# A three-head attention kernel: one clamp per block on GpSimd

## Chip, cores and metric

One NeuronCore of one Trainium2 chip. The metric is the device time of one launch in microseconds (us), the median of several runs. The profile comes from one further execution.

## What is computed

The reference runs two graph layers over N = 2048 nodes with 128 features each. What matters here is the first one's attention, with the same matrix `adj` for nodes and edges:

```python
att = jnp.where(edge_adj > 0, e_plus[None, :], NEG_INF)
att = jnp.where(edge_adj < 0, e_minus[None, :], att)
att = jax.nn.softmax(att, axis=1)
return att * edge_adj @ hW          # one head of three, summed over heads
```

Two GRU cells follow (one fed by `adj @ x`, one by the attention), then a normalisation, then a second layer `A_norm @ h` with a degree-normalised `adj`, and a last normalisation.

## The kernel before

The program has a front part (sign masks, scores, softmax denominators as logarithms, the first GRU cell), a loop over 64 blocks that forms the attention weights and multiplies them, and a tail (the second layer's matrix products and the last normalisation). A flag computed on the chip picks the path `fast()`; only that path runs here.

**The loop.** The target columns are cut into NC = 4 chunks of 512, the sources into NB = 16 tiles of 128, so block b stands for chunk c = b // 16 and tile j = b % 16. For each block the three heads have a tile of 128 x 512 fp32 in `weights`, which has ESLOT = 4 slots; block b uses slot b % 4. The steps of a block are:

1. Clamp, once per head: `max(lse_row + row_depth, 0)`, from the row `lse_row` and a per-partition scalar. VectorE does it in `depths(b)` (L1336, a `tensor_scalar` with add and max), ScalarE in `other_depths(b)` (L814, Relu with a bias). Both wait until product b - 4 has left the slot (`block_done`).
2. `block_exp(b)`, ScalarE, L821: exp(-x) over all three heads, 128 x 1536.
3. `weigh(b)`, VectorE, L1350: multiplied by the block of `adj` in `ring`, 128 x 1536, two SBUF inputs.
4. `product(b)`, TensorE, L1895: three fp32 matrix products of 512 columns, recorded as six instructions.

`clamp_heads(b)` splits step 1: in chunk 0 VectorE has two heads and ScalarE one; in chunks 1 to 3 VectorE has one and ScalarE two. That makes 80 clamps on VectorE and 112 on ScalarE.

**Order on the queues**, written out by hand. ScalarE: exp of block b + 1, clamps of block b + 2, then whatever is due beside it: row sums of `adj` (L744, six in chunk 0), the read of the accumulated chunk (`support`, L839), gate reads (L772), the tanh of the second GRU cell (`candidate`, L843), a scaled bias (L863). VectorE: weigh b, clamps of b + 2, then in chunks 1 to 3 the work of the previous chunk's GRU cell: `node_gated` at j = 7, `node_mixed` at j = 9 (L1233 to L1240 and L1392, L1394, six operations in a chain that begins with a wait for the tanh), `node_rows` at j = 13 (L1247 to L1284), and `norm_factors`, `projected` (L1402) and `keep` at j = 0, 2 and 4 of chunks 2 and 3. TensorE: the product of block b, the cell's matrix products between, and in chunk 3 sixteen products of the second layer (L1936).

**GpSimd** has little to do in `fast()`: for chunks 1 to 3 it zeroes the diagonal in four 128 x 128 squares of `ring` (`square_diagonal`, L633) once their load has landed, and it raises eight columns to the power -1/2 (`power`, L642) once `node_rows` has them ready; VectorE's `norm_factors` waits for that. VectorE waits for the diagonal ahead of blocks 20, 40 and 60.

Of the kernel before, what the change touches and what calls it, by code (L numbers as in the profile page):

```python
# [9 lines left out]
HEADS = 3  # L10
NB = N // P
RING = 4
SLOTS = 2 * RING
BANK = 512
NC = N // BANK
TPC = BANK // P
BPG = N // BANK
# [7 lines left out]
ESLOT = 4  # L25
# [19 lines left out]
ALU = mybir.AluOpType  # L45
# [8 lines left out]
def need(eng, sem, value):  # L54

    if isinstance(value, int) and value <= 0:
        return
    eng.wait_ge(sem, value)
# [70 lines left out]
def position(j):  # L129

    return TPC * (j % TPC) + j // TPC
# [47 lines left out]
    return HEADS - 1 if j % 3 else HEADS - 2  # L179


def clamp_heads(b):

    if b < NB:
        return HEADS - 1
    return 1


def row(ap):
# [4 lines left out]
def build(nc, t):  # L194
    with ExitStack() as ctx:
# [36 lines left out]
        row_depth = sb("neg_depth", [P, NB * HEADS])  # L232
# [39 lines left out]
        def at(first, words):  # L272
            return arena[:, first:first + words]

        per_block = HEADS * BANK
        weights = at(0, ESLOT * per_block).rearrange("p (s h c) -> p s h c", s=ESLOT, h=HEADS)
# [15 lines left out]
        def early(first, words):  # L292
# [10 lines left out]
        lse_row = at(6144, 2 * per_block).rearrange("p (s h c) -> p s h c", s=2, h=HEADS)  # L303
# [43 lines left out]
            level_split unsat_ready dens_ready den_mm log_step log_exp lse_mm lse_ready lse_stored lse_in0 lse_in1 diag_rows_in0 diag_rows_in1  # L347
            even_read odd_read
            spread_mm nscore_ready scaled minus_mm minus_out minus_stored minus_in0 minus_in1
            prep mask_ready rowsum_done paused plus_scored minus_step scored exp_done rden_ready nmin_ready  # L350
            group_ready diag_built bcast_mm bcast_out depth other_depth minus_depth exp_block
            minus_block minus_weight weighted block_done
            acc_done acc_read s_mm s_evac gate_sum gate_ready const_ready
# [3 lines left out]
        S = {n: sem(n) for n in names}  # L357
        loads = [S[f"load{k}"] for k in range(SLOTS)]
        lse_in = [S["lse_in0"], S["lse_in1"]]
# [22 lines left out]
        def block_of(b):  # L382

            return b // NB, b % NB
# [233 lines left out]
        @block.gpsimd  # L618
        def _(pool):

            nc.gpsimd.memset(minus_half[:, :], -0.5).then_inc(S["const_ready"], 1)
            nc.gpsimd.memset(top_bias[:, :], TOP).then_inc(S["const_ready"], 1)
            nc.gpsimd.memset(terms[:, :, :, :], 0.0).then_inc(S["const_ready"], 1)
            pool.wait_ge(S["consts_in"], 16 * len(const_loads))
            nc.gpsimd.tensor_copy(count_sel[:, :], den_sel[:, 1, :]).then_inc(S["count_ready"], 1)
            pool.wait_ge(S["offdiag_in"], 16)
            pool.wait_ge(S["const_ready"], 3)

            def square_diagonal(slot, g):

                for b in range(BPG):
                    d = ring[:, slot, b * BANK + b * P:b * BANK + (b + 1) * P]
                    last = nc.gpsimd.tensor_tensor(d, d, offdiag[:, :], ALU.mult)  # L633
                return last

            pool.wait_ge(loads[RING], 32)
            square_diagonal(RING, 0).then_inc(S["diag_ready"], 1)

            def power(c):

                pool.wait_ge(S["powers_ready"], c + 1)
                nc.gpsimd.tensor_tensor(powers[:, :], powers[:, :], minus_half[:, :], ALU.pow).then_inc(S["pow_done"], 1)  # L642

            def final_powers(pieces):
                for n, (first, last) in enumerate(pieces):
                    pool.wait_ge(S["fin_var"], n + 1)
                    nc.gpsimd.tensor_tensor(rstd2[:, first:last], var2[:, first:last], minus_half[:, 0:last - first],
                                            ALU.pow).then_inc(S["pow2_done"], 1)

            def fast():  # L650
                for c in range(1, NC):
                    pool.wait_ge(loads[RING + c], 16 * (c + 2))
                    square_diagonal(RING + c, c).then_inc(S["diag_ready"], 1)
                    power(c - 1)
                power(NC - 1)
                final_powers(GROUPS)

            def general():
                def diagonals(c, values, sem_ready, count, spread, tiles=slice(0, TPC)):

                    n = tiles.stop - tiles.start
                    pool.wait_ge(sem_ready, count)
                    need(pool, S["bcast_mm"], spread)
                    nc.gpsimd.tensor_tensor(
                        spread_src[:, :, tiles, :],
                        ident[:, :].unsqueeze(1).unsqueeze(1).broadcast_to([P, HEADS, n, P]),
                        values[:, :, tiles].unsqueeze(3).broadcast_to([P, HEADS, n, P]),
                        ALU.mult).then_inc(S["diag_built"], 1)

                def group(c, g):  # L670

                    slot = ASLOT + g % 2
                    pool.wait_ge(loads[slot], 32 * c + 16 * (FIRST_TILES + g // 2 + 1))
                    if g != c:
                        need(pool, S["group_ready"], NC * c + g)
                        nc.gpsimd.memset(no_diagonal[:, :], 0.0).then_inc(S["group_ready"], 1)
                    else:
                        square_diagonal(slot, g).then_inc(S["group_ready"], 1)

                def keep(c):  # L680

                    pool.wait_ge(S["x1_done"], TPC * c + TPC)
                    nc.gpsimd.tensor_copy(x1[:, TPC * c:TPC * (c + 1), :], x1s[:, :, :]).then_inc(S["x1_kept"], 1)

                def body(c):
                    diagonals(c, rden, S["rden_ready"], c + 1, 2 * HEADS * c + HEADS)
                    for g in range(1, NC):
                        group(c, g)
                    if c < NC - 1:
                        diagonals(c + 1, nmin_set, S["nmin_ready"], TPC + c + 1, 2 * HEADS * c + 2 * HEADS)  # L690
                    if c:
                        power(c - 1)
                    if c < NC - 1:
                        group(c + 1, 0)
                    if c:
                        keep(c - 1)
                pool.wait_ge(S["late_in"], 16 * len(late_loads))
                group(0, 0)
                for k in range(TPC):
                    diagonals(0, nmin_set, S["nmin_ready"], k + 1, 0, slice(k, k + 1))  # L700
                for c in range(NC):
                    body(c)
                power(NC - 1)
                keep(NC - 1)
                final_powers([(TPC * c, TPC * (c + 1)) for c in range(NC)])

            with pool.If(flagged(pool) > 0):
                general()
            with pool.Else():
                fast()  # L710

        @block.scalar
        def _(act):
# [81 lines left out]
            def fast():  # L795
# [10 lines left out]
                def other_depths(b):  # L806

                    c, j = block_of(b)
                    if j == 0:
                        act.wait_ge(lse_in[c % 2], 16 * (c // 2 + 1))  # L810
                    need(act, S["block_done"], b - ESLOT + 1)
                    for h in range(clamp_heads(b), HEADS):
                        column = HEADS * position(j) + h
                        last = nc.scalar.activation(weights[:, j % ESLOT, h, :], lse_row[:, c % 2, h, :], ACT.Relu,  # L814
                                                    bias=row_depth[:, column:column + 1])
                    last.then_inc(S["other_depth"], 1)

                def block_exp(b):
                    act.wait_ge(S["depth"], b + 1)
                    act.wait_ge(S["other_depth"], b + 1)  # L820
                    nc.scalar.activation(weights[:, b % ESLOT, :, :], weights[:, b % ESLOT, :, :], ACT.Exp,  # L821
                                         scale=-1.0).then_inc(S["exp_block"], 1)
# [61 lines left out]
                for b in range(NB * NC):  # L884
                    c, j = block_of(b)
# [26 lines left out]
                for n, (first, last) in enumerate(PIECES):  # L912
                    c = first // TPC
# [174 lines left out]
        def _(dve):  # L1088
# [238 lines left out]
            def fast():  # L1327
                def depths(b):

                    c, j = block_of(b)  # L1330
                    if j == 0:
                        dve.wait_ge(lse_in[c % 2], 16 * (c // 2 + 1))
                    need(dve, S["block_done"], b - ESLOT + 1)
                    for h in range(clamp_heads(b)):
                        column = HEADS * position(j) + h
                        last = V.tensor_scalar(weights[:, j % ESLOT, h, :], lse_row[:, c % 2, h, :],  # L1336
                                               row_depth[:, column:column + 1], 0.0, ALU.add, ALU.max)
                    last.then_inc(S["depth"], 1)
# [114 lines left out]
                for b in range(NB * NC):  # L1453
                    c, j = block_of(b)
# [17 lines left out]
                c = NC - 1  # L1472
# [716 lines left out]
```

## Time and profile before

| | |
|---|---|
| median of 3 runs | 417.05 us (415.21 to 418.23) |
| the profiled execution, its own time | 417.83 us |
| its span, first to last instruction | 416.0 us |
| TensorE products busy | 376.3 us (90%) |
| ScalarE busy | 275.6 us (66%) |
| VectorE busy | 253.2 us (61%) |
| GpSimd busy | 27.4 us (7%), 31 instructions |

PE is TensorE, ACT ScalarE, DVE VectorE, POOL GpSimd. Busy shares are means over the whole span; the loop runs from 137 to 355 us. Busy time of TensorE is modelled, so the start-to-start spacing of its instructions is what counts. An instruction's duration overlaps the next one's by some 0.1 us on VectorE and ScalarE, so what a step costs its engine is also read from start to start.

### The profile page before, as it was taken

To read this page: it belongs to the slowest core of one execution; us is meant where nothing else is said; L and a number is where in the kernel's file an instruction comes from. 1 tells how busy PE (TensorE), PEld (TensorE's weight loads), DVE (VectorE), ACT (ScalarE), POOL (GpSimd) and SP (SyncE) were. 2 spreads that over 40 slices of the span, in tenths; PEclk is the share of its full clock that TensorE was granted. 3 is DMA by queue.
4 is the path that set the end of the run, shared out by engine and by line. 5 is a ranking of instruction groups with operands and counts; after the bars stand their busy time and mean duration, and the time that the engine had idled before them with its cause. 6 is when DMAs were issued, how large, how long until landed. Compare 5 with 4: busy or idle time off the path is not lost.

```text
span 416.0 us, 3603 instructions
## 1 busy us (share of the span) xinstructions
PE 376.3 (90%) x1196; PEld 163.8 (39%) x1196; DVE 253.2 (61%) x477; ACT 275.6 (66%) x333; POOL 27.4 (7%) x31
## 2 busy tenths in 40 slices
PE   3999999997993799999978999969999999999990
PEld 1443333443441344333434444424444444444440
DVE  0515444052267998967677979798696666185054
ACT  1577555269647999999977899968997562311015
POOL 1000000100000000300000600002100002001011
PEclk9999999999998699999996999989999999999996
DMA  8999069998808544222550582313302327663003
GB/s 268 374 424 415 17 236 352 403 407 351 373 2 291 199 165 152 103 83 94 202 202 0 204 302 101 101 26 101 102 0 91 111 102 296 220 239 154 0 0 101
DMA packets 24765, 76.61 MB, mean 184 GB/s; under 512 B 2929, under 2 KB 9250, under 8 KB 18466
## 3 DMA queue, kind: packets, MB, share of 16 engines
q1 hardware_dynamic: 23586, 75.87, 48.9%
q10 hardware_dynamic: 1152, 0.43, 0.5%
q8 instruction: 11, 0.18, 0.2%
q14 instruction: 16, 0.13, 0.1%
HBM read 75.22 MB, written 1.07 MB: 183 GB/s over the span
## 4 chain that ended last, share of the span: by engine, by line
PE 60%; ACT 21%; DVE 9%; issue 7%; DMA 2%; SPq 0%; ACTq 0%; DVEq 0%
PE ps L1895 16%; PE ps L1936 13%; PE ps L1753 11%; ACT arena L821 8%; ACT arena L814 8%; PE ps L1808 3%; PE ps L1777 3%; PE ps L1866 3%; DVE arena L1350 2%; PE ps L1910 2%; PE ps L1829 2%; PE ps L1831 2%; DMA xT<-in_xT 2%; PE ps L1760 1%; PE ps L1912 1%
## 5 line engine op out<-in xcount | busy, mean ns | idle before, releaser
L1895 PE MATMUL ps<-arena 128*128 128x512 f32 x384 | 178.1, 614 | 17.1 <-DVE arena L1350 16.9
L1350 DVE TENSOR_TENSOR arena<-arena,ring 128x1536 f32<-128x1536 f32 x64 | 112.6, 1760 | 11.1 <-ACT arena L821 11.1
L1895 PEld LDWEIGHTS ps<-arena 128*128 128x128 f32 x384 | 73.9, 196 | 113.2 <-issue 94.7
L821 ACT ACTIVATE arena<-arena 128x1536 f32<-128x1536 f32 x64 | 94.5, 1478 | 18.2 <-DVE arena L1336 15.8
L814 ACT ACTIVATE arena<-arena,neg_depth 128x512 f32<-128x512 f32 x112 | 74.8, 709 | 9.4 <-PE ps L1895 9.2
L1936 PE MATMUL ps<-ring,supT 128*128 128x512 f32 x128 | 57.9, 592 | 0.0
L1336 DVE TENSOR_SCALAR arena<-arena,neg_depth 128x512 f32<-128x512 f32 x80 | 37.8, 490 | 17.4 <-PE ps L1895 17.3
L1753 PE MATMUL ps<-ring,x_nat 128*128 128x512 f32 x96 | 45.1, 608 | 0.0
L734 ACT ACTIVATE arena<-ring 128x2048 fp8e4<-128x2048 f32 x16 | 30.2, 1907 | 15.8 <-DVE ring L1127 15.8
L1130 DVE TENSOR_SCALAR arena<-ring 128x2048 bf16<-128x2048 f32 x16 | 19.6, 1227 | 29.7 <-PE ps L1764 29.6
L1936 PEld LDWEIGHTS ps<-ring,supT 128*128 128x128 f32 x128 | 23.8, 190 | 27.3 <-issue 27.3
L744 ACT ACTIVATE arena<-ring 128x2048 bf16<-128x2048 f32 x16 | 30.4, 1901 | 4.1 <-DMA ring<-in_adj 3.6
L1753 PEld LDWEIGHTS ps<-ring,x_nat 128*128 128x128 f32 x96 | 17.1, 189 | 22.0 <-issue 21.7
L642 POOL TENSOR_TENSOR powers<-powers,minus_half 128x8 f32<-128x8 f32 x4 | 10.9, 2718 | 182.4 <-DVE powers L1284 182.4
L633 POOL TENSOR_TENSOR ring<-ring,offdiag 128x128 f32<-128x128 f32 x16 | 11.0, 720 | 160.6 <-DMA ring<-in_adjT 160.6
L915 ACT ACTIVATE arena<-ps 128x512 f32<-128x512 f32 (+1 forms) x5 | 2.5, 511 | 24.0 <-PE ps L1936 24.0
L1486 DVE SCALAR_TENSOR_TENSOR arena<-ps,r_all,nsT 128x128 f32<-128x128 f32 x16 | 4.6, 343 | 16.6 <-PE ps L1854 16.6
L1808 PE MATMUL ps<-ring,x_nat 128*128 128x512 f32 x32 | 14.6, 601 | 0.0
L1910 PE MATMUL ps<-arena,wih 128*128 128x512 f32 x24 | 12.6, 608 | 1.6 <-ACT g_h L772 1.6
L1866 PE MATMUL ps<-arena,supT 128*32 128x512 fp8e4 x192 | 10.9, 379 | 2.6 <-issue 2.6
L1402 DVE SCALAR_TENSOR_TENSOR supT<-ps,scale_chunk,x1s 128x128 f32<-128x128 f32 x16 | 4.5, 343 | 14.5 <-ACT x1s L863 14.5
L1777 PE MATMUL ps<-gatW,xT 128*128 128x384 f32 x32 | 13.3, 554 | 0.0
(156 smaller groups left out, 269.0 us busy)
## 6 DMA issues: line engine op xcount, KB each, us to landing
ring<-in_adjT SPq DMA_DIRECT2D x48, 1024.0 KB, 5.8
ring<-in_adj SPq DMA_DIRECT2D x16, 1024.0 KB, 8.2
arena<-lse_rows SPq DMA_DIRECT2D x4, 768.0 KB, 6.3
xT<-in_xT SPq DMA_DIRECT2D x1, 1024.0 KB, 6.6
arena<-in_diag_row SPq DMA_DIRECT2D x4, 256.0 KB, 5.2
x_nat<-in_x SPq DMA_DIRECT2D x1, 768.0 KB, 14.9
out<-arena SPq DMA_DIRECT2D x1, 512.0 KB, 3.3
x_nat<-in_x SPq DMA_DIRECT2D x1, 256.0 KB, 9.6
```

Source lines behind the costliest of these rows:

```text
L734: nc.scalar.activation(sign[:, jb, :], ring[:, row_slot(jb), :], ACT.Sign, saturate=False).then_inc(S["sign_ready"], 1)
L744: return nc.scalar.activation(out, ring[:, slot, :], ACT.Copy, accum_out=rowsum[:, bass.ds(i, 1)])
L814: last = nc.scalar.activation(weights[:, j % ESLOT, h, :], lse_row[:, c % 2, h, :], ACT.Relu, bias=row_depth[:, column:column + 1])
L821: nc.scalar.activation(weights[:, b % ESLOT, :, :], weights[:, b % ESLOT, :, :], ACT.Exp, scale=-1.0).then_inc(S["exp_block"], 1)
L1336: last = V.tensor_scalar(weights[:, j % ESLOT, h, :], lse_row[:, c % 2, h, :], row_depth[:, column:column + 1], 0.0, ALU.add, ALU.max)
L1350: V.tensor_tensor(weights[:, e, :, :], weights[:, e, :, :], adj_block.unsqueeze(1).broadcast_to([P, HEADS, BANK]), ALU.mult).then_inc(S["w ...
L1753: mm(ps[:, c, :], x_nat[:, jb, :], ring[:, row_slot(jb), c * BANK:(c + 1) * BANK], start=jb == 0, stop=jb == NB - 1, skip_group_check=True)
L1777: mm(bank, xT[:, j * P:(j + 1) * P], gatW[:, :, :].rearrange("p h f -> p (h f)"), start=True, stop=True).then_inc(S["gat_mm"], 1)
L1808: last = mm(ps[:, 0, :], x_nat[:, j, :], ring[:, RING + g, b * BANK:(b + 1) * BANK], start=j == 0, stop=j == NB - 1, skip_group_check=True)
L1866: last = mm(ps[STRIP * c:STRIP * (c + 1), LEVEL_BANK, :], terms[:, s, position(b), :], sign[:, b, c * BANK:(c + 1) * BANK], start=b == 0 a ...
L1895: last = mm(ps[:, acc_bank(c), :], gat_x[:, j, h, :], weights[:, j % ESLOT, h, :], start=j == 0 and h == 0, stop=j == NB - 1 and h == HEAD ...
L1936: return mm(ps[:, CONV_BANKS[c], :], gmat[:, jb, :], ring[:, slot, c * BANK:(c + 1) * BANK], start=jb == 0, stop=stop, skip_group_check=True)
```

## The change

One head per engine in all 64 blocks: head 0 on VectorE, head 1 on GpSimd, head 2 on ScalarE. GpSimd runs `pool_clamp(b)`, a `tensor_scalar` with add and max on 128 x 512 fp32, with the same wait on the slot; `block_exp(b)` waits for it too, through a new semaphore `pool_depth`. GpSimd's other work is put between its clamps: the diagonals of chunk c = 1, 2, 3 behind the clamps of block 14, 34 and 54, the powers behind the clamps of block 31, 47 and 63.

```diff
@@ -179,11 +179,7 @@
     return HEADS - 1 if j % 3 else HEADS - 2
 
 
-def clamp_heads(b):
-
-    if b < NB:
-        return HEADS - 1
-    return 1
+VECTOR_HEAD, POOL_HEAD, SCALAR_HEAD = range(HEADS)
 
 
 def row(ap):
@@ -347,7 +343,7 @@
-            prep mask_ready rowsum_done paused plus_scored minus_step scored exp_done rden_ready nmin_ready
+            prep mask_ready rowsum_done paused plus_scored minus_step scored exp_done pool_depth rden_ready nmin_ready
@@ -648,10 +644,26 @@
                                             ALU.pow).then_inc(S["pow2_done"], 1)
 
             def fast():
-                for c in range(1, NC):
-                    pool.wait_ge(loads[RING + c], 16 * (c + 2))
-                    square_diagonal(RING + c, c).then_inc(S["diag_ready"], 1)
-                    power(c - 1)
+                def pool_clamp(b):
+
+                    c, j = block_of(b)
+                    if j == 0:
+                        pool.wait_ge(lse_in[c % 2], 16 * (c // 2 + 1))
+                    need(pool, S["block_done"], b - ESLOT + 1)
+                    column = HEADS * position(j) + POOL_HEAD
+                    nc.gpsimd.tensor_scalar(weights[:, j % ESLOT, POOL_HEAD, :], lse_row[:, c % 2, POOL_HEAD, :],
+                                            row_depth[:, column:column + 1], 0.0, ALU.add,
+                                            ALU.max).then_inc(S["pool_depth"], 1)
+
+                pool.wait_ge(S["bound"], 3)
+                for b in range(NB * NC):
+                    pool_clamp(b)
+                    for c in range(1, NC):
+                        if b == NB * (c - 1) + BPG * (c + 1) + 6:
+                            pool.wait_ge(loads[RING + c], 16 * (c + 2))
+                            square_diagonal(RING + c, c).then_inc(S["diag_ready"], 1)
+                    if b % NB == NB - 1 and b >= NB:
+                        power(b // NB - 1)
                 power(NC - 1)
                 final_powers(GROUPS)
@@ -809,7 +821,7 @@
                     if j == 0:
                         act.wait_ge(lse_in[c % 2], 16 * (c // 2 + 1))
                     need(act, S["block_done"], b - ESLOT + 1)
-                    for h in range(clamp_heads(b), HEADS):
+                    for h in [SCALAR_HEAD]:
                         column = HEADS * position(j) + h
                         last = nc.scalar.activation(weights[:, j % ESLOT, h, :], lse_row[:, c % 2, h, :], ACT.Relu,
                                                     bias=row_depth[:, column:column + 1])
@@ -817,6 +829,7 @@
 
                 def block_exp(b):
                     act.wait_ge(S["depth"], b + 1)
+                    act.wait_ge(S["pool_depth"], b + 1)
                     act.wait_ge(S["other_depth"], b + 1)
                     nc.scalar.activation(weights[:, b % ESLOT, :, :], weights[:, b % ESLOT, :, :], ACT.Exp,
                                          scale=-1.0).then_inc(S["exp_block"], 1)
@@ -1331,7 +1344,7 @@
                     if j == 0:
                         dve.wait_ge(lse_in[c % 2], 16 * (c // 2 + 1))
                     need(dve, S["block_done"], b - ESLOT + 1)
-                    for h in range(clamp_heads(b)):
+                    for h in [VECTOR_HEAD]:
                         column = HEADS * position(j) + h
                         last = V.tensor_scalar(weights[:, j % ESLOT, h, :], lse_row[:, c % 2, h, :],
                                                row_depth[:, column:column + 1], 0.0, ALU.add, ALU.max)
```

## Rows read from the trace of the kernel before

**Rows 1.** Groups by line, whole span: busy us, mean ns, then idle before with releaser

```profile
L1895 PE MATMUL ps<-arena 128*128 128x512 f32 x384 | 178.1, 614 | 17.1 <-DVE arena L1350 16.9
L814 ACT ACTIVATE arena<-arena,neg_depth 128x512 f32<-128x512 f32 x112 | 74.8, 709 | 9.4 <-PE ps L1895 9.2
L1336 DVE TENSOR_SCALAR arena<-arena,neg_depth 128x512 f32<-128x512 f32 x80 | 37.8, 490 | 17.4 <-PE ps L1895 17.3
```

**Rows 2.** Busy time by stretch: part of chunk 1, and chunk 3

```profile
core 0: us, PE busy (x) PEld busy (x) DVE busy (x) ACT busy (x) POOL busy (x), PEclk, DMA share, GB/s
219.00:231.00 12.00, 11.48 (x24) 5.16 (x25) 9.70 (x23) 9.94 (x11) 0.00 (x0) 0.76 0.12 41
287.90:355.00 67.10, 66.77 (x165) 30.01 (x165) 47.50 (x79) 46.55 (x56) 5.97 (x6) 1.00 0.31 118
```

**Rows 3.** Timeline of TensorE: start us, us, instruction, merged count, [idle before <-releaser]

```profile
153.20 26.64 PE L1895 MATMUL ps<-arena 128*128 128x512 f32 x60
180.48 8.45 PE L1895 MATMUL ps<-arena 128*128 128x512 f32 x18 [0.65 <-DVE arena L1350]
...
197.57 1.13 PE L1910 MATMUL ps<-arena,wih 128*128 128x512 f32 x2 [0.92 <-ACT g_h L772]
...
219.52 5.41 PE L1895 MATMUL ps<-arena 128*128 128x512 f32 x6 [3.66 <-DVE arena L1350]
...
274.75 4.37 PE L1895 MATMUL ps<-arena 128*128 128x512 f32 x6 [3.65 <-DVE arena L1350]
```

**Rows 4.** Timeline of ScalarE: first two blocks of chunk 0, then chunk 1

```profile
152.72 1.48 ACT L821 ACTIVATE arena<-arena 128x1536 f32<-128x1536 f32 x1
...
154.91 1.48 ACT L821 ACTIVATE arena<-arena 128x1536 f32<-128x1536 f32 x1
...
179.95 1.48 ACT L821 ACTIVATE arena<-arena 128x1536 f32<-128x1536 f32 x1
181.34 1.32 ACT L814 ACTIVATE arena<-arena,neg_depth 128x512 f32<-128x512 f32 x2
182.75 1.48 ACT L821 ACTIVATE arena<-arena 128x1536 f32<-128x1536 f32 x1
```

**Rows 5.** Timeline of VectorE: three waits for ScalarE in chunks 1 and 2

```profile
184.27 1.76 DVE L1350 TENSOR_TENSOR arena<-arena,ring 128x1536 f32<-128x1536 f32 x1 [0.57 <-ACT arena L821]
...
213.46 0.69 DVE L1233 TENSOR_TENSOR g_i<-xT,g_h 128x512 f32<-128x512 f32 x1 [1.92 <-ACT g_h L843]
...
246.25 1.12 DVE L1402 SCALAR_TENSOR_TENSOR supT<-ps,scale_chunk,x1s 128x128 f32<-128x128 f32 x4 [2.83 <-ACT x1s L863]
```

**Rows 6.** Timeline of GpSimd: a fill, then products and powers beside the loop

```profile
0.82 1.38 POOL L623 MEMSET supT<- 128x1536 bf16 x1
...
231.65 3.08 POOL L642 TENSOR_TENSOR powers<-powers,minus_half 128x8 f32<-128x8 f32 x1 [61.85 <-DVE powers L1284]
234.69 4.04 POOL L633 TENSOR_TENSOR ring<-ring,offdiag 128x128 f32<-128x128 f32 x4
...
298.17 1.70 POOL L633 TENSOR_TENSOR ring<-ring,offdiag 128x128 f32<-128x128 f32 x4 [9.08 <-DMA ring<-in_adjT]
376.17 1.64 POOL L642 TENSOR_TENSOR powers<-powers,minus_half 128x8 f32<-128x8 f32 x1 [26.32 <-DVE powers L1284]
```

**Rows 7.** Timeline of VectorE in the same stretch, 231 to 239 us

```profile
231.48 1.75 DVE L1350 TENSOR_TENSOR arena<-arena,ring 128x1536 f32<-128x1536 f32 x1
233.15 0.48 DVE L1336 TENSOR_SCALAR arena<-arena,neg_depth 128x512 f32<-128x512 f32 x1
233.54 1.75 DVE L1350 TENSOR_TENSOR arena<-arena,ring 128x1536 f32<-128x1536 f32 x1
235.21 0.68 DVE L1336 TENSOR_SCALAR arena<-arena,neg_depth 128x512 f32<-128x512 f32 x1
235.81 2.01 DVE L1350 TENSOR_TENSOR arena<-arena,ring 128x1536 f32<-128x1536 f32 x1
237.75 0.68 DVE L1336 TENSOR_SCALAR arena<-arena,neg_depth 128x512 f32<-128x512 f32 x1
```


## Prediction

> **What bounds the kernel now.** I read the groups by line first, then the timelines of TensorE, ScalarE, VectorE and GpSimd through the loop, and last the busy time of three stretches. The groups [rows 1] show what the change touches: 112 clamps of 709 ns on ScalarE and 80 of 490 ns on VectorE. They also show how little TensorE idles ahead of its products, 17.1 us in all over 64 blocks, its start included.
>
> The timeline of TensorE [rows 3] shows the rate it can keep. Sixty instructions, ten blocks of chunk 0, take 26.64 us without a gap, so a block costs TensorE 2.66 us. In chunk 1 three blocks take 8.45 us, 2.82 each, behind a gap of 0.65: there something else sets the pace. ScalarE's timeline [rows 4] names it. In chunk 0 an exp follows the last after 154.91 - 152.72 = 2.19 us; in chunk 1, with two clamps between, after 182.75 - 179.95 = 2.80. VectorE in chunk 1 waits for that exp, 0.57 us ahead of a `weigh` [rows 5]. So in plain blocks of chunks 1 to 3 ScalarE sets the pace at 2.80, with TensorE close behind at 2.66. Where the cell's or the second layer's products are added, TensorE sets it: in chunk 3 it is busy for 66.77 of 67.10 us [rows 2].
>
> Two larger gaps of TensorE, 3.66 and 3.65 us [rows 3], come from `node_mixed`: VectorE waits 1.92 us for the tanh [rows 5], works through its chain, and only then weighs the next block. After the first of them a block takes 5.41 us, after the second 4.37; the granted clock of the first of these stretches is 0.76 [rows 2], so part of it ran at 1.2 instead of 2.4 GHz.
>
> **What is removed.** ScalarE loses 48 clamps, 0.61 us of spacing each (2.80 - 2.19), and stops setting the pace in chunks 1 to 3. What this can give back is what TensorE waits now in ScalarE's stretches [rows 3]: 0.65, then 8.45 - 3 x 2.66 = 0.47, then 0.92 ahead of the gate product, together 2.0 us in chunk 1. In chunk 2 and 3 a `projected` wait of 2.83 us for ScalarE [rows 5] lies in the same place, but VectorE's lead hides it from TensorE, so I take nothing there. VectorE loses 16 clamps in chunk 0, 233.54 - 233.15 = 0.39 us of spacing each [rows 7], 6.2 us in all. TensorE is continuous in chunk 0, so this gives nothing by itself; it makes room.
>
> **What is added: 64 clamps on GpSimd, and what they do to VectorE.** No row shows a `tensor_scalar` on GpSimd. Its own time hardly matters, as it has 2.7 us per block. What matters is that the two engines hold each other up. Four squares of 128 x 128 take GpSimd 1.70 us at 298 us, where VectorE stands still, but 4.04 us at 235 us, beside `weigh` and clamps. A power takes 1.64 us alone at 376 us and 3.08 at 232 us [rows 6], ending at 234.73, 1.5 us behind the `weigh` beside it (231.48 + 1.75, [rows 7]). VectorE pays as well [rows 7]: undisturbed, a clamp's spacing is 0.39 us and a `weigh`'s 235.21 - 233.54 = 1.67; while the squares run they are 235.81 - 235.21 = 0.60 and 237.75 - 235.81 = 1.94. One GpSimd operation slips in between two of VectorE's and costs VectorE 0.21 to 0.27 us, mean 0.24. Call this the hold.
>
> The Trainium skill (SBUF — State Buffer, Who interferes with whom) says that VectorE's faster `tensor_scalar` and its operations with two SBUF inputs share a port with GpSimd under an exclusive lock, and that the second to come is blocked for the whole instruction; the rows agree, with 0.21 to 0.27 us per operation.
>
> The hold of the new clamp is the unknown, bounded by two rows. The square reads 2 x 128 elements per partition and holds 0.24 us: 0.94 ns for each operand read. The clamp reads 512, so 0.48 us if reads set it; the fill [rows 6], 1536 elements in 1.38 us or 0.90 ns each, would make it 0.46. If the square's price is per output element, 1.88 ns, the clamp holds 0.96 us. The lower end is nearest in kind, one tensor read and one written, but two arithmetic steps on the way may cost something: I take 0.55 us and keep 0.46 and 0.96 for the range.
>
> The Trainium skill (GPSIMD Engine Reference, 4.1 Engine selection) calls one-input operations roughly line-rate; at the hold of 0.46 us which that is closest to, the sum below would be 0.8 us lower. No run here shows it yet.
>
> With 0.55 us, a plain block costs VectorE 1.67 + 0.39 + 0.55 = 2.61 us, just under TensorE's 2.66, so in plain blocks the hold is covered by TensorE (uncovered it would be 64 x 0.55 = 35 us). It is not covered where VectorE's chain alone feeds a waiting TensorE, and where GpSimd's own queue is late:
>
> 1. `node_mixed` and `node_rows` in chunks 1 and 2, four places. Products finish while the chain runs, which frees slots and lets GpSimd clamp into the chain. One hold each: 4 x 0.55 = +2.2 us. In chunk 3 TensorE has second-layer products to do meanwhile: nothing.
> 2. The power ahead of the clamp of block 32, and of block 48. It ends at 231.65 + 3.08 = 234.73 [rows 6]; the clamp then gets the port behind the `weigh` that ends at 235.21 [rows 7], and with 0.55 and some 0.2 to start is done near 235.95. The exp (1.48) then ends at 237.45, where VectorE with its own holds would be ready near 236.7 (231.48 + 2 x 2.61): +0.7 us each, +1.5 for two.
> 3. The four squares behind block 14 and 34, 4.04 us each time, hold up the next clamp. A clamp's slot is free about 3 us before its exp wants it, as VectorE still has a block (2.61) and a clamp (0.39) to do; 4.04 - 3.0 leaves about +1 us each, +2.0. Behind block 54 TensorE has work: nothing. What the squares cost VectorE they cost already.
> 4. The extra wait of ScalarE on the new semaphore: nothing, as it has 2.61 - 2.19 = 0.4 us per block to spare. Behind it are queued the clamp of the next block, gate reads and the tanh. The tanh comes earlier by the clamp that is gone (0.61) and later by a hold (0.55): nothing.
>
> 5. Ahead of the loop GpSimd clamps blocks 0 to 3 as soon as `lse_row` has landed. VectorE has one clamp less before the first exp (-0.39) and takes one hold (+0.55): nothing.
>
> Queues of SP: its loads wait for `block_done` and shift with it; nothing is moved past them.
>
> Sum against the profiled execution's own 417.83 us: -2.0 + 2.2 + 1.5 + 2.0 = +3.7, so 421.5. That execution lies 0.8 above the median of 417.05; for the median, 417.05 + 3.7 = 420.8, rounded to **421 us**, 1% slower. With the hold at 0.46 the three items are 0.4, 0.2 and 0.2 less: 420.0.
>
> **Rivals.**
> *The hold sets the pace (slower).* At 0.96 us a plain block costs VectorE 3.02 us, 0.36 over TensorE. It decides from a hold of 0.60 (2.66 - 2.06) on. Over the 16 blocks of chunk 0, some 20 of chunks 1 and 2 without cell products and 4 of chunk 3 this is 40 x 0.36 = 14.4; item 1 becomes 4 x 0.96 = 3.8, items 2 and 3 grow by two times 0.41 each, to 2.3 and 2.8; the 2.0 of ScalarE are not had. Together +23.3: 440 us at the upper end of the price, 432 halfway (hold 0.78: 40 x 0.18 = 7.2, items 3.1, 2.0 and 2.5, together +14.8). For it: the unknown arithmetic on GpSimd. Against: the fill's 0.90 ns. The Trainium skill (Perfetto Trace Analysis, Optimizing Scalar/DVE Operations) warns that moving work between VectorE and GpSimd might not help, as they share a read port; the rows bear out the sharing, not yet the size.
> *ScalarE's relief wins (faster).* If holds fall into VectorE's waits and the chain of `node_mixed` gets its tanh 0.6 us earlier, TensorE's gaps of 3.66 and 3.65 shrink and its clock may stay up: the slow blocks behind them cost 5.41 - 2.66 = 2.75 and 4.37 - 2.66 = 1.71 us too much. All of it is -2.0 - 1.2 - 4.5 = -7.7, 409 us. For it: TensorE falls to the slower level only after the long gap. Against: each gap also takes in a hold, and 3 us of gap stay.
> *GpSimd's own queue fails to keep up.* If a clamp took over 2.6 us on GpSimd itself, all 64 would set the pace; a 128-element square alone takes 0.4, so this needs six times that for four times the elements. At 3.0 us per block it would be +22, 439 us.
>
> **Chances.** The forecast's case (hold 0.46 to 0.65, queues as summed) 0.6, with a range of its own of 416 to 425; slower by the hold 0.2; faster 0.15; GpSimd's queue 0.05. About 1%, 4.2 us, is what a measurement of this kernel can tell from no change, and the forecast sits at that edge: of its 0.6 I give 0.35 to within 1% and 0.25 to slower. So faster 0.15, same 0.35, slower 0.5. The range reaches to the middle of the faster case and the middle of the hold's case and somewhat beyond: 412 to 435.
>
> **What would show it.** The spacing of VectorE's `weigh` to its clamp and on, in plain blocks: 2.06 + hold. An exp spacing set by VectorE or TensorE instead of 2.80. GpSimd's clamps lengthened to the end of the `weigh` beside them. Exps of blocks 32 and 48 waiting for GpSimd, and those behind the squares. TensorE's gaps after the chains, near 4.2 instead of 3.66. The forecast is wrong if the hold lies outside 0.46 to 0.65, if holds land in waits, or if the slow stretch of the clock vanishes.

## The result and the profile after

The changed kernel takes 433.65 us (432.83 to 434.09 in four runs) against 416.78 for the kernel before in the same comparison: a ratio of 1.040, 95% interval 1.036 to 1.045. That is 16.9 us slower, inside the forecast's range and four and a half times the forecast's own sum of +3.7. Its profiled span is 431.8 us, 15.8 more than before.

Groups of instructions by line, changed kernel, whole span, with the idle time ahead of each and what ended it:

```profile
L654 POOL TENSOR_SCALAR arena<-arena,neg_depth 128x512 f32<-128x512 f32 x64 | 167.7, 2630 | 98.6 <-DMA arena<-lse_rows 53.8
L1908 PE MATMUL ps<-arena 128*128 128x512 f32 x384 | 182.2, 625 | 27.5 <-DVE arena L1363 27.5
L834 ACT ACTIVATE arena<-arena 128x1536 f32<-128x1536 f32 x64 | 94.7, 1481 | 69.1 <-POOL arena L654 49.2
L1349 DVE TENSOR_SCALAR arena<-arena,neg_depth 128x512 f32<-128x512 f32 x64 | 41.1, 644 | 10.2 <-PE ps L1908 10.2
L826 ACT ACTIVATE arena<-arena,neg_depth 128x512 f32<-128x512 f32 x64 | 45.3, 709 | 2.7 <-PE ps L1908 2.7
```

The clamps stand at 64 each, as the change says. The first row is the surprise: one clamp takes GpSimd 2.63 us on average. The third says what comes of it: ScalarE's exp waits 49.2 us for GpSimd. TensorE idles 27.5 us ahead of its products instead of 17.1 [rows 1].

One line's instructions, changed kernel, min/median/max in ns: GpSimd's clamp, VectorE's clamp and VectorE's `weigh`:

```profile
L654 POOL TENSOR_SCALAR arena<-arena,neg_depth x64: 1988/2335/5701, 130.1 to 358.9; 128x512 f32<-128x512 f32 x64
L1349 DVE TENSOR_SCALAR arena<-arena,neg_depth x64: 473/486/917, 134.8 to 358.8; 128x512 f32<-128x512 f32 x64
L1363 DVE TENSOR_TENSOR arena<-arena,ring x64: 1743/1753/2186, 137.0 to 364.0; 128x1536 f32<-128x1536 f32 x64
```

VectorE's two operations are longer by at most 917 - 473 = 0.44 and 2186 - 1743 = 0.44 us: that is the hold, just under the lower bound of 0.46. So the hold is as short as the forecast could have hoped, and the clamp itself is long.

Timeline of TensorE, changed kernel, the places that answer to [rows 3]:

```profile
138.91 15.84 PE L1908 MATMUL ps<-arena 128*128 128x512 f32 x30 [8.87 <-DVE arena L1363]
...
184.15 7.99 PE L1908 MATMUL ps<-arena 128*128 128x512 f32 x18 [0.25 <-DVE arena L1363]
...
204.86 13.04 PE L1908 MATMUL ps<-arena 128*128 128x512 f32 x30
222.71 4.54 PE L1908 MATMUL ps<-arena 128*128 128x512 f32 x6 [4.82 <-DVE arena L1363]
...
243.50 4.47 PE L1908 MATMUL ps<-arena 128*128 128x512 f32 x6 [2.25 <-DVE arena L1363]
247.80 1.05 PE L1937 MATMUL ps<-l1c,x1T 128*128 128x128 f32 x8
...
285.60 5.49 PE L1908 MATMUL ps<-arena 128*128 128x512 f32 x6 [5.83 <-DVE arena L1363]
...
307.44 4.54 PE L1908 MATMUL ps<-arena 128*128 128x512 f32 x6 [2.25 <-DVE arena L1363]
311.81 1.05 PE L1937 MATMUL ps<-l1c,x1T 128*128 128x128 f32 x8
```

The same places in the kernel before, from its timeline of TensorE: the end of the plain blocks of chunk 1, blocks 30 to 32, and the product of the cell (L1924):

```profile
202.82 13.04 PE L1895 MATMUL ps<-arena 128*128 128x512 f32 x30
...
233.28 7.99 PE L1895 MATMUL ps<-arena 128*128 128x512 f32 x18 [0.19 <-DVE arena L1350]
241.11 1.05 PE L1924 MATMUL ps<-l1c,x1T 128*128 128x128 f32 x8
...
295.48 1.05 PE L1924 MATMUL ps<-l1c,x1T 128*128 128x128 f32 x8
```

Set side by side, the time goes in steps. The loop begins 1.6 us later (138.91 against 137.29). Of that, 1.3 arise ahead of GpSimd's first clamp; the run with the rebalanced split below, whose front part is that of the kernel before, has 1.7 at the same place, so these 1.3 are not put down to the clamps. Blocks 15 to 17, at 180.48 before, start 3.7 later; block 26, at 219.52 before, 3.2 later: chunk 1 up to here gains a little. Then the product at 241.11 is 6.7 late, block 42 (274.75 before) 10.9, and the product at 295.48 is 16.3 late. From there TensorE's own work sets the pace and nothing more is lost. So some 9.0 us arise at the two turns of a chunk (3.2 to 6.7, and 10.9 to 16.3), 4.2 between them, and the rest in chunk 0 and ahead of the loop.

The turns are not all waiting. TensorE waits 2.25 us ahead of block 32 and again ahead of block 48, where the kernel before goes through without a gap. The block behind that wait then lasts 4.30 and 4.37 us from start to start, where blocks 30 to 32 of the kernel before take 2.61 each. Busy time by stretch shows why (the granted clock is the number ahead of the last two): 0.61 for block 32 of the changed kernel, so part of it ran at 1.2 instead of 2.4 GHz, and 1.00 for these blocks before. The first line is of the changed kernel, the second of the kernel before:

```profile
243.45:247.80 4.35, 4.30 (x6) 1.89 (x7) 4.21 (x8) 3.37 (x5) 4.35 (x4) 0.61 1.05 413
225.00:241.00 16.00, 15.81 (x40) 6.96 (x39) 14.87 (x33) 13.98 (x16) 7.08 (x5) 1.00 0.42 143
```

The chain of the work that ended last shows a turn, changed kernel, 227 to 253 us (start, us, what):

```profile
227.35 5.88 POOL arena L654 x2
233.22 0.94 issue
...
234.20 3.10 POOL powers L638
237.30 8.00 POOL arena L654 x3
245.30 4.69 POOL ring L629 x4
249.99 1.99 POOL arena L654
...
252.05 0.07 ACT arena L834
```

For 25 us the chain hardly leaves GpSimd: two clamps, the power, three clamps, the four squares and one more clamp, one behind the other. The only pause is the 0.94 us ahead of the power, whose operands come from VectorE. ScalarE's exps of that stretch start when a clamp ends (its timeline):

```profile
240.10 1.49 ACT L834 ACTIVATE arena<-arena 128x1536 f32<-128x1536 f32 x1 [4.46 <-POOL arena L654]
...
252.05 1.48 ACT L834 ACTIVATE arena<-arena 128x1536 f32<-128x1536 f32 x1 [4.08 <-POOL arena L654]
```

### The profile page after: what moved, and what is told of

Its sections match the earlier page's. It is cut to its first block, busy times and chain, and to the rows that moved or that the text cites. A ratio compares the mean times of both kernels' runs of the same rounds, so it can differ in the third digit from the quotient of the medians.

```text
span 431.8 us, 3610 instructions
## 1 busy us (share of the span) xinstructions
PE 380.4 (88%) x1196; PEld 165.3 (38%) x1196; DVE 262.4 (61%) x461; ACT 246.7 (57%) x285; POOL 196.3 (45%) x95
## 4 chain that ended last, share of the span: by engine, by line
PE 64%; POOL 13%; ACT 8%; DVE 7%; issue 5%; DMA 2%; SPq 0%; ACTq 0%; DVEq 0%; POOLq 0%
PE ps L1908 21%; PE ps L1949 13%; POOL arena L654 11%; PE ps L1766 10%; PE ps L1821 3%; PE ps L1790 3%; ACT arena L834 3%; PE ps L1879 3%; PE ps L1923 2%; DVE arena L1363 2%; PE ps L1842 2%; PE ps L1925 2%; PE ps L1844 2%; DMA xT<-in_xT 2%; ACT arena L826 2%
## 5 line engine op out<-in xcount | busy, mean ns | idle before, releaser
L654 POOL TENSOR_SCALAR arena<-arena,neg_depth 128x512 f32<-128x512 f32 x64 | 167.7, 2630 | 98.6 <-DMA arena<-lse_rows 53.8
L1908 PE MATMUL ps<-arena 128*128 128x512 f32 x384 | 182.2, 625 | 27.5 <-DVE arena L1363 27.5
L834 ACT ACTIVATE arena<-arena 128x1536 f32<-128x1536 f32 x64 | 94.7, 1481 | 69.1 <-POOL arena L654 49.2
L1363 DVE TENSOR_TENSOR arena<-arena,ring 128x1536 f32<-128x1536 f32 x64 | 114.5, 1790 | 23.7 <-ACT arena L834 23.3
L1908 PEld LDWEIGHTS ps<-arena 128*128 128x128 f32 x384 | 75.0, 199 | 126.6 <-issue 94.6
L1349 DVE TENSOR_SCALAR arena<-arena,neg_depth 128x512 f32<-128x512 f32 x64 | 41.1, 644 | 10.2 <-PE ps L1908 10.2
L826 ACT ACTIVATE arena<-arena,neg_depth 128x512 f32<-128x512 f32 x64 | 45.3, 709 | 2.7 <-PE ps L1908 2.7
L629 POOL TENSOR_TENSOR ring<-ring,offdiag 128x128 f32<-128x128 f32 x16 | 12.3, 799 | 60.7 <-DMA ring<-in_adjT 60.7
L746 ACT ACTIVATE arena<-ring 128x2048 fp8e4<-128x2048 f32 x16 | 30.2, 1908 | 15.8 <-DVE ring L1140 15.8
L1766 PEld LDWEIGHTS ps<-ring,x_nat 128*128 128x128 f32 x96 | 17.1, 189 | 22.0 <-issue 21.7
L638 POOL TENSOR_TENSOR powers<-powers,minus_half 128x8 f32<-128x8 f32 x4 | 10.9, 2732 | 29.6 <-DVE powers L1297 29.6
L643 POOL TENSOR_TENSOR arena<-arena,minus_half 128x4 f32<-128x4 f32 (+1 forms) x3 | 3.7, 1217 | 29.7 <-DVE arena L1297 29.7
L1499 DVE SCALAR_TENSOR_TENSOR arena<-ps,r_all,nsT 128x128 f32<-128x128 f32 x16 | 4.6, 345 | 16.3 <-PE ps L1867 16.3
```

The source lines that it names most:

```text
L654: nc.gpsimd.tensor_scalar(weights[:, j % ESLOT, POOL_HEAD, :], lse_row[:, c % 2, POOL_HEAD, :], row_depth[:, column:column + 1], 0.0, ALU.add,
L746: nc.scalar.activation(sign[:, jb, :], ring[:, row_slot(jb), :], ACT.Sign, saturate=False).then_inc(S["sign_ready"], 1)
L1363: V.tensor_tensor(weights[:, e, :, :], weights[:, e, :, :], adj_block.unsqueeze(1).broadcast_to([P, HEADS, BANK]), ALU.mult).then_inc(S["w ...
L1766: mm(ps[:, c, :], x_nat[:, jb, :], ring[:, row_slot(jb), c * BANK:(c + 1) * BANK], start=jb == 0, stop=jb == NB - 1, skip_group_check=True)
L1908: last = mm(ps[:, acc_bank(c), :], gat_x[:, j, h, :], weights[:, j % ESLOT, h, :], start=j == 0 and h == 0, stop=j == NB - 1 and h == HEAD ...
```

## Experiments

The diffs are shortened: long expressions stand as short names, and some comments stand for lines left out. Two theories. *Own time*: a clamp takes GpSimd 2.0 us and more, so it comes late, and the power and the squares behind it make it later. *Hold*: what counts is the 0.44 us that each clamp takes from VectorE.

**The price of the operation alone.** Six operations at the head of GpSimd's queue:

```diff
+            src, dst = g_i[:, 0, :], g_i[:, 1, :]
+            nc.gpsimd.memset(src, 1.0)
+            nc.gpsimd.tensor_scalar(dst, src, src[:, 0:1], 0.0, ALU.add, ALU.max)
+            nc.gpsimd.tensor_scalar(dst[:, 0:256], src[:, 0:256], src[:, 0:1], 0.0, ALU.add, ALU.max)
+            nc.gpsimd.tensor_scalar(dst, src, 2.0, 0.0, ALU.add, ALU.max)
+            nc.gpsimd.tensor_scalar(dst, src, 2.0, None, ALU.max)
+            nc.gpsimd.tensor_copy(dst, src)
+            nc.gpsimd.tensor_tensor(dst, src, src, ALU.mult)      # each waits for the one ahead
```

> The kernel before, with six operations put at the head of GpSimd's queue, where VectorE and the loop are not running, each waiting for the last: the clamp on 512 columns, the clamp on 256, the clamp with a constant in place of the per-partition scalar, one step (max with a constant) on 512, a copy of 512, a product of two inputs of 512. Theory 'own time' (the clamp is slow inside GpSimd): the clamp takes 2.0 us here too, 256 columns about half, and the time falls with the number of arithmetic steps (one step 1.2, copy 0.6). Theory 'hold' (the clamp is short and is stretched by VectorE's port): the clamp takes 0.6 to 1.0 us here. The kernel's time stays at 417 by both.

Timeline of GpSimd in that run, in the order of the diff:

```profile
0.82 0.53 POOL L624 MEMSET g_i<- 128x512 f32 x1
1.45 2.00 POOL L626 TENSOR_SCALAR g_i<-g_i 128x512 f32<-128x512 f32 x1
3.55 1.14 POOL L628 TENSOR_SCALAR g_i<-g_i 128x256 f32<-128x256 f32 x1
4.78 1.92 POOL L631 TENSOR_SCALAR g_i<-g_i 128x512 f32<-128x512 f32 x1
6.78 1.50 POOL L633 TENSOR_SCALAR g_i<-g_i 128x512 f32<-128x512 f32 x1
8.34 0.61 POOL L635 COPY g_i<-g_i 128x512 f32<-128x512 f32 x1
9.04 1.04 POOL L637 TENSOR_TENSOR g_i<-g_i 128x512 f32<-128x512 f32 x1
```

The clamp takes 2.00 us with nothing beside it. From 256 to 512 columns it grows by 0.86 us, 3.4 ns a column; the second step costs 0.42 (1.92 against 1.50), the per-partition scalar 0.08. A copy of the same tile takes 0.61, and a product of the tile with itself, two inputs, 1.04, half of the clamp. The run's time, 418.93 against 417.9, is one run and inside its scatter.

**The hold without the lateness.**

```diff
                 for b in range(NB * NC):
+                    need(pool, S["bench"], b)
+                    need(pool, S["block_done"], b - ESLOT + 1)
+                    nc.gpsimd.tensor_scalar(dens, xT[:, c * BANK:(c + 1) * BANK], row_depth[:, column:column + 1],
+                                            0.0, ALU.add, ALU.max)          # no exp waits for it
```

> The kernel before, with its own split of the clamps, and beside it a clamp of 512 columns per block on GpSimd at the same pace and in the same order with powers and squares as in the changed kernel, reading another tensor and writing to unused space: nothing but its own order waits for it. So VectorE pays every hold, and no exp waits for GpSimd; the powers and squares still stand behind these clamps. Theory 'hold': most of the loss is here, 428 to 434 us. Theory 'own time': VectorE's holds cost little, 416 to 421 us.

422.45 against 417.9 us, ratio 1.012 (1.007 to 1.016): +4.5, just above what the first theory allowed and far below the second's. By its groups VectorE's clamp costs 667 ns instead of 490 and its `weigh` 1771:

```profile
L1366 DVE TENSOR_TENSOR arena<-arena,ring 128x1536 f32<-128x1536 f32 x64 | 113.3, 1771 | 4.3 <-ACT arena L837 4.1
L1352 DVE TENSOR_SCALAR arena<-arena,neg_depth 128x512 f32<-128x512 f32 x80 | 52.0, 667 | 12.7 <-PE ps L1911 12.6
```

The hold is real, and in this split of the clamps it is worth at most 4.5 us, about a quarter of the loss. The powers and squares still stood behind these clamps, so part of the 4.5 may be theirs; and TensorE's wait ahead of its first product alone grew from 8.56 to 9.82 us, where the changed kernel has 8.87.

**The lateness without the hold.**

```diff
+                    nc.gpsimd.tensor_tensor(pacer, plus_two, minus_half, ALU.pow)   # 8 columns, where the clamp would be
...
                     act.wait_ge(S["depth"], b + 1)
+                    act.wait_ge(S["bench"], b + 1)
```

> The kernel before with its own split of the clamps, and on GpSimd, in the place of each clamp of the changed kernel, a power of 8 columns (1.64 us alone, 3.1 beside a weigh, and no hold on VectorE that the rows show); every exp waits for it. The powers and squares stand behind these as in the changed kernel. So there is the lateness without the hold, and ScalarE has no relief. Theory 'own time': most of the loss comes with it, 425 to 433 us. Theory 'hold': 417 to 419 us.

428.99 against 417.66 us, 1.029 (1.023 to 1.036): +11.3, with VectorE's clamp at 504 ns and `weigh` at 1759, hardly touched. Groups by line:

```profile
L658 POOL TENSOR_TENSOR pacer<-plus_two,minus_half 128x8 f32<-128x8 f32 x64 | 123.4, 1928 | 135.7 <-PE ps L1911 79.8 <-DMA arena<-lse_rows 53.8
L1366 DVE TENSOR_TENSOR arena<-arena,ring 128x1536 f32<-128x1536 f32 x64 | 112.5, 1759 | 18.8 <-ACT arena L837 18.8
L1352 DVE TENSOR_SCALAR arena<-arena,neg_depth 128x512 f32<-128x512 f32 x80 | 38.9, 504 | 15.8 <-PE ps L1911 15.8
```

A step of 1.9 us on GpSimd that every exp waits for costs two thirds of the loss with no hold to speak of, and the waits ahead of blocks 32 and 48 are there again, with 1.56 and 1.57 us. With the run before, 11.3 and 4.5 come near the 16.9 of the change; the two also differ from it in that ScalarE keeps its clamps, and both have the powers and squares in the queue, so the sum is no proof.

**GpSimd's queue: the power later, then the squares away too.**

```diff
-                    if b % NB == NB - 1 and b >= NB:
-                        power(b // NB - 1)
+                    if b in (2 * NB + 1, 3 * NB + 1):
+                        power(b // NB - 2)
```

> The changed kernel, with the power moved on GpSimd's queue from ahead of the clamp of block 32 (48) to behind the clamp of block 33 (49). Theory 'own time': the clamp of block 32 no longer stands behind 3.1 us of power; the two places that cost 4.4 us each lose about 3, 427 to 429 us. Theory 'hold': the holds are the same, 433 us.

426.6 us (1.021, 1.016 to 1.026): 7.05 less than the changed kernel's 433.65, some 3.5 for each of two powers moved by two clamps. TensorE's waits of 2.25 us ahead of blocks 32 and 48 are gone, and the slow blocks with them. (In the comparison of this run the kernel before had 417.9 us, in that of the changed kernel 416.78, so differences between changed kernels are good to about 1 us.) The second run also takes the squares from GpSimd's loop:

```diff
-                            square_diagonal(RING + c, c).then_inc(S["diag_ready"], 1)     # GpSimd
+                            V.tensor_tensor(d, d, offdiag[:, :], ALU.mult)                # VectorE, ahead of the weigh
```

> As the run with the power later, and the squares of chunks 1 to 3 zeroed on VectorE ahead of the weigh that needs them: GpSimd has the clamps and two late powers in the loop. Theory 'own time': another 1.5 to 3 us off, 424 to 427 us, still slower than before, as a clamp of 2.0 to 2.9 us stays ahead of each exp. Theory 'hold': VectorE has twelve small products more, 433 to 435 us.

421.52 us (1.009, 1.006 to 1.012): another 5.1 less, more than expected, though VectorE has twelve more products. ScalarE's exp now waits 31.8 us for GpSimd instead of 49.2:

```profile
L831 ACT ACTIVATE arena<-arena 128x1536 f32<-128x1536 f32 x64 | 94.7, 1480 | 58.3 <-POOL arena L654 31.8 <-DVE arena L1346 24.7
```

So 12.1 of the 16.9 us go with what stood between the clamps on GpSimd's queue; all 64 clamps and their holds are still there. The 3.6 us that are left above the kernel before are the clamps' lateness and their holds, less ScalarE's relief; this run does not part them.

**A shorter clamp with the same hold.**

```diff
-                    nc.gpsimd.tensor_scalar(w, lse_row, row_depth, 0.0, ALU.add, ALU.max)
+                    nc.gpsimd.tensor_scalar(w, lse_row, minus_depth_col, None, ALU.max)
+                    # ScalarE: Exp of heads 0 and 2 in one, of head 1 alone with bias=minus_depth_col
```

> The changed kernel, with GpSimd's clamp as one arithmetic step instead of two: max(lse_row, -depth), which took 1.50 us alone where two steps took 2.00. The depth that is missing is added in the exp of that head, which ScalarE now runs by itself (1024 and 512 columns, some 0.2 us more per block; ScalarE has 0.4 to spare). GpSimd reads and writes as much as before, so the hold on VectorE should stay 0.44. Theory 'own time': 0.4 to 0.5 us less in every clamp, so the GpSimd queue catches up: 425 to 430 us. Theory 'hold': 433 us or a little more.

428.24 us (1.029, 1.023 to 1.034), 5.4 less than the changed kernel. The clamp's shortest time is 1552 ns instead of 1988, its median 2161 instead of 2335:

```profile
L655 POOL TENSOR_SCALAR arena<-arena,minus_depth_col x64: 1552/2161/3682, 129.3 to 352.4; 128x512 f32<-128x512 f32 x64
```

VectorE's clamp stays at 662 ns, so the hold did not shrink, and the gain goes with the clamp's time. It is not the waits that fell: those ahead of blocks 32 and 48 are still 2.20 us, and all ahead of the products sum to 27.9 instead of 27.5. But TensorE is busy 375.3 us instead of 380.4, with less of it at the slower clock (block 48 lasts 2.68 us from start to start, not 4.37), and the wait of 1.66 us ahead of a cell product in chunk 2 is gone.

**Half the columns, in both orders of the queue.**

```diff
+                    half = slice(0, BANK // 2)          # GpSimd; VectorE clamps slice(BANK // 2, BANK) as well
```

> The changed kernel, with GpSimd clamping 256 of its head's 512 columns (1.14 us alone) and VectorE the other 256 (some 0.27 us of spacing). The hold halves to 0.22, so VectorE's block stays at about the same cost (0.27 more, 0.22 less). Theory 'own time': 418 to 423 us, what is left being the power and the squares in front of a clamp. Theory 'hold': VectorE is no better off, 432 to 434 us.

> Half the columns on GpSimd as in the run before, and besides the power behind the clamp of block 33 (49) and the squares on VectorE. Theory 'own time': the queue of GpSimd is out of the way, and what is left is ScalarE's relief against VectorE's holds: 413 to 418 us, no slower than the kernel before. Theory 'hold': 420 us or more, as in the run with clamps only.

422.69 us (1.014, 1.010 to 1.019) with the power and squares where the change has them; 419.14 (1.005, 1.002 to 1.007) with both out of the way, 1.1 us above what was expected at most. In the first of them TensorE still waits 1.65 us ahead of blocks 32 and 48, but the blocks behind these waits last 2.68 us: they stayed fast. So half the clamp in the change's own order brings 11.0 us, and the whole clamp in a freed queue 12.1: the two overlap, and most of the loss needs both a long clamp and other work ahead of it in the queue. Even the best order leaves the clamps on GpSimd a little slower than the kernel before. That put the other half of the forecast in question: is ScalarE's relief worth anything?

**ScalarE's relief alone.**

```diff
-    if b < NB:
+    if c == 0 or (c == 1 and j < 7) or (c > 1 and j < 4):
         return HEADS - 1
```

> The kernel before, without GpSimd in the clamps: VectorE takes two heads not only in chunk 0 but also in the first 7 blocks of chunk 1 and the first 4 of chunks 2 and 3, where ScalarE sets the pace (2.80 us a block) and VectorE waits for it. ScalarE's relief alone, with no hold and no queue: the gaps of 2.0 us of TensorE in chunk 1 close, and perhaps another 1 us in chunks 2 and 3: 414 to 417 us. If VectorE's two clamps cost it the lead that it needs for its chains: 418 to 420 us.

418.0 against 418.04 us, 1.001 (0.998 to 1.003): nothing in the time. By TensorE's timeline of this run the wait of 0.92 ahead of the gate product is gone, and three blocks behind the gap of 0.65 take 7.99 instead of 8.45. That gap itself and the long gaps behind `node_mixed` are as before or longer:

```profile
181.73 7.99 PE L1896 MATMUL ps<-arena 128*128 128x512 f32 x18 [0.65 <-DVE arena L1351]
...
202.43 13.04 PE L1896 MATMUL ps<-arena 128*128 128x512 f32 x30
...
219.13 4.26 PE L1896 MATMUL ps<-arena 128*128 128x512 f32 x6 [3.66 <-DVE arena L1351]
...
274.15 5.49 PE L1896 MATMUL ps<-arena 128*128 128x512 f32 x6 [4.02 <-DVE arena L1351]
```

From block 15 to block 21 TensorE takes 20.70 us (181.73 to 202.43), where the kernel before takes 22.34 (180.48 to 202.82) [rows 3] and the changed kernel 20.71 (184.15 to 204.86). So ScalarE's relief is worth 1.6 us in chunk 1, as a piece of the timeline. In this execution two things hide it: the loop began 1.7 us later, and the block behind the second long gap took 5.49 us instead of 4.37. Whether the gain is lost this way each time is not shown.

**A version that beats both.** The gaps that no clamp touches are those of the chain. The split of the last run is kept, and the chain is split:

```diff
                     if j == 9:
                         node_mixed(c - 1)              # now without turned_rows
+                    if j == 10:
+                        turned_rows(c - 1)
```

> The kernel before without GpSimd in the clamps, with VectorE's second head in the first blocks of chunks 1 to 3 as in the run of the rebalanced split, and the last two of the six operations of the node_mixed chain put one block later, behind the next weigh. The chain that TensorE waits for at 219 and 275 us is 1.45 us shorter, so its gaps of 3.66 and 3.65 us should fall to some 2.2 each, and the slow block behind them may go too: 411 to 416 us. If ScalarE's wait for the tanh and not the chain sets the gap: 417 to 418 us.

413.49 against 417.66 us, 0.991 (0.988 to 0.995). As the split of the clamps alone changed nothing in the time, the 4.2 us go with the chain. The gaps are 2.13 and 2.14 instead of 3.66 and 3.65. The block behind the second costs 2.84, at a granted clock of 1.00; the one behind the first still 4.11, at 0.69:

```profile
215.97 4.11 PE L1898 MATMUL ps<-arena 128*128 128x512 f32 x6 [2.13 <-DVE arena L1351]
...
269.37 2.84 PE L1898 MATMUL ps<-arena 128*128 128x512 f32 x6 [2.14 <-DVE arena L1351]
```

## Why the prediction was wrong in size

Half of the chances lay on slower, and it is slower; the size was off by more than four times. That the time lies inside the range is luck: the range reached so far up for a long hold, which did not come. Point by point:

- *What bounds the kernel* and *what is removed*: the pace of 2.80 is gone, and the -2.0 us is there: TensorE is 1.6 us quicker from block 15 to block 21, and its gap ahead of block 15 is 0.25 instead of 0.65. In the changed kernel it is buried under the rest, and alone it did not show in the time.
- *The step that failed* is "its own time hardly matters, as it has 2.7 us per block", with the estimate of 0.55 and 0.2 us until a clamp is done. The clamp takes 2.00 us alone and 2.63 on average in the loop. The reasoning took its price from operations of another kind: a 128 x 128 product of 0.46 us and a fill. On the same 512 columns a product takes half the time of this clamp. Throughput was not the only question either: a clamp stands between a freed slot and an exp, so its whole time is on a path that had some 3 us of room, by the forecast's own item 3.
- *Item 2*, the power: +0.7 us per place was forecast. A wait of 2.25 us came, and a slow block that costs 1.7 more; moving the powers brought 3.5 per place. With 2.0 or more instead of 0.75 us for the clamp behind the power, and another clamp behind that, the room is gone: the exp of block 32 waited 4.46 us. The slow block was put at nothing here, though the faster rival prices such blocks.
- *Item 3*, the squares: +1 us each was forecast; taking them away brought 5.1 in all. The forecast let each set of squares meet a queue that was otherwise on time. At 245.30 it stands behind a power and three clamps, all late.
- *Item 1*, the chains: four holds, 2.2 us, were forecast; the four gaps grew by 3.8 us. Those behind `node_mixed` are 4.82 and 5.83 us, where the forecast said 4.2; those behind `node_rows` grew by 0.2 each. Part of this is again GpSimd's own time: the chain that ended last runs from two clamps at 207.69 (5.58 us) over the exp and the ScalarE clamp behind them to the tanh, and from there through `node_mixed` to the block at 222.71.
- *Plain blocks* were forecast to lose nothing. In chunk 0 TensorE waits 0.77, 0.51 and 1.10 us ahead of blocks 9, 11 and 13. The chain that ended last leads from there over ScalarE, which has no pause and a row sum of 1.90 us in every second block, back to two clamps of GpSimd that took 6.09 us at 154.84.
- *The hold*: 0.55 was taken, 0.46 to 0.96 bounded it, and a VectorE operation that is held lasts up to 0.44 longer. With one hold a plain block costs VectorE 2.06 + 0.44 = 2.50, under TensorE's 2.66, as forecast; with the clamps off the path it is worth at most 4.5 us in all.
- *The rivals*: the one that came nearest is GpSimd's queue, with 5 chances in 100. Its condition, over 2.6 us on GpSimd itself, was not met by the clamp alone (2.00 us, nearly five times the 0.43 of a square) and just met by the mean in the loop (2.63). The 439 us it gave assumed 3.0 us in all 64 blocks; more than half of the loss came at the turns instead, where power and squares stand. The slower rival named the right size by the wrong cause.

The Trainium skill (GPSIMD Engine Reference, 4.1 Engine selection) has one-input operations at roughly line-rate: the copy at 0.61 us for 512 columns comes nearest to that, the two-step clamp at 2.00 us, four times the 0.48 us that VectorE takes for it, does not agree, and the measurement decides. The Trainium skill (SBUF — State Buffer, Who interferes with whom) has the loser blocked for the whole instruction: here clamps of 2.0 us and more made no clamp or `weigh` of VectorE longer by more than 0.44, and again the measurement decides.

What stays open: why a clamp of 2.0 us holds VectorE for only 0.44, why some clamps take up to 5.70 us, and how much of the 4.5 us of the idle clamps belongs to the powers and squares behind them.

## What to carry to other kernels

An operation moved to an idle engine has two prices, what it takes from the others and how long it takes itself, and where the next step waits for it the second counts as soon as it is longer than the room on that path, however idle the engine is. Price it from a row of the same kind of operation, not of the same size; where there is none, its own time needs a range as wide as the contention's. And look at what else stands in that engine's queue: here 12.1 of the 16.9 us went when the powers were moved and the squares taken away. Where a new wait falls on TensorE, look also at the clock of the block behind it: here a wait of 2.25 us brought a slow block of 1.7 more.

## What the runs showed of the hardware

On 512 fp32 columns GpSimd took 0.53 us for a fill, 0.61 for a copy, 1.04 for a product of two tensors, 1.50 for a one-step and 2.00 for a two-step `tensor_scalar`. A two-step one is thus slower than a two-input product. Beside VectorE's work the clamp's median rises to 2.34 us and its longest to 5.70, while VectorE's clamps and `weigh` operations get no more than 0.44 us longer. Behind TensorE's waits of 2.25 us at the two turns the next block ran in part at the slower clock (granted clock 0.61 for each), behind 2.13 us too (0.69), behind 2.14 us it stayed at 1.00.
